# Graph layer on one core: one sixth of each row's dot product over ScalarE and GpSimd, and adj loaded in units of two row tiles

**Trace summary.** How to read it: one execution, slowest core, us unless ns; L and a number is a source line. 1 busy time by engine, 2 the same in 40 slices (tenths; PEclk the granted TensorE clock), 3 DMA queues, 4 the chain that set the end, 5 groups by cost and what they waited for, 6 DMA issues and landing times.

```text
span 639.0 us, 7232 instructions
## 1 busy us (share of the span) xinstructions
PE 554.3 (87%) x2112; PEld 379.1 (59%) x2112; DVE 607.9 (95%) x818; ACT 141.4 (22%) x411; POOL 14.5 (2%) x14
## 2 busy tenths in 40 slices
PE   0689999999989899888998888889888899999996
PEld 0566666666666566565665556566555666666664
DVE  7999999999989899898998989899898999999998
ACT  3542212222121122121221221221211221222121
POOL 0071000000000000000000000000000000000000
PEclk9899999999989999999999999989999999999999
DMA  9999999999999999999999999999999999999997
GB/s 374 440 410 418 446 427 431 431 437 429 431 437 441 425 431 444 426 443 431 422 444 423 431 443 423 434 432 434 431 444 428 428 433 429 421 427 429 428 426 315
DMA packets 11847, 272.70 MB, mean 427 GB/s; under 512 B 1472, under 2 KB 1600, under 8 KB 3776
## 3 DMA queue, kind: packets, MB, share of 16 engines
q1 hardware_dynamic: 11120, 271.78, 99.1%
q10 hardware_dynamic: 720, 0.85, 0.4%
HBM read 270.53 MB, written 2.10 MB: 427 GB/s over the span
## 4 chain that ended last, share of the span: by engine, by line
DMA 40%; PE 33%; DVE 19%; issue 6%; DVEq 1%; ACT 0%; SPq 0%
DMA adj_rows<-adj 39%; PE gram L326 33%; DVE adj_rows L273 15%; DVE h L247 1%; DVE squares L234 1%; DVE total L228 1%; DVEq L273 1%; DVE hilo L257 1%; DMA base<-x 1%; DVE hilo L256 0%; DVE h L229 0%; ACT hT L401 0%; DVEq L282 0%; PE gram L338 0%; DVE rstd L242 0%
## 5 line engine op out<-in xcount | busy, mean ns | idle before, releaser
L273 DVE SCALAR_TENSOR_TENSOR adj_rows<-adj_rows,gram 128x1536 f32<-128x1536 f32 (+1 forms) x384 | 577.2, 1572 | 24.0 <-PE gram L326 13.5
L326 PE MATMUL gram<-hT,weights 128*128 128x512 f32 x2048 | 543.2, 409 | 56.9 <-DVE adj_rows L273 54.0
L326 PEld LDWEIGHTS gram<-hT,weights 128*128 128x128 f32 x2048 | 369.8, 190 | 229.3 <-DVE adj_rows L273 158.3
L405 ACT CAST weights<-hT 128x128 fp32r (+1 forms) x64 | 27.5, 429 | 344.8 <-PE gram L326 330.6
L439 ACT ACTIVATE unread<-partial 128x6 f32 (+1 forms) x63 | 13.2, 209 | 113.5 <-DVE adj_rows L273 113.4
L273 DVE DVE_READ_ACCUMULATOR adj_rows<-adj_rows,gram (+1 forms) x384 | 31.6, 82 | 0.0
L338 PE MATMUL gram<-ident,hilo 128*128 128x128 f32 x64 | 11.6, 344 | 22.6 <-DVE hilo L257 21.9
L407 ACT CAST weights<-hT 64x128 fp32r (+1 forms) x64 | 28.4, 444 | 0.7
L406 ACT CAST weights<-hT 64x128 fp32r (+1 forms) x64 | 28.3, 443 | 0.7
L338 PEld LDWEIGHTS gram<-ident,hilo 128*128 128x128 f32 x64 | 9.3, 178 | 25.0 <-issue 17.5
L443 ACT ACTIVATE base<-base,outer (+1 forms) x63 | 22.0, 349 | 7.2
(11 more groups left out here) (19 smaller groups left out, 8.1 us busy)
## 6 DMA issues: line engine op xcount, KB each, us to landing
adj_rows<-adj SPq DMA_DIRECT2D x22, 6144.0 KB, 24.8
adj_rows<-adj SPq DMA_DIRECT2D x21, 4096.0 KB, 25.6
adj_rows<-adj SPq DMA_DIRECT2D x18, 2048.0 KB, 25.3
out<-base SPq DMA_DIRECT2D x1, 1792.0 KB, 31.1
adj_rows<-adj SPq DMA_DIRECT2D x1, 1536.0 KB, 26.1
adj_rows<-adj SPq DMA_DIRECT2D x1, 1280.0 KB, 28.9
base<-x SPq DMA_DIRECT2D x3, 256.0 KB, 3.9
base<-x ACTq DMA_DIRECT2D x3, 256.0 KB, 4.2
```

Of the source, the lines that this page charges most:

```text
L273: return nc.vector.scalar_tensor_tensor(out=a, in0=a, scalar=-R_CONST, in1=products, op0=ALU.mult, op1=ALU.mult, accum_out=accum)
L326: ins = nc.tensor.matmul(out_j, weights[:, k % 2, s, :], hT[:, c + j:c + j + BANK], start=(s == 0), stop=(s == 1))
L405: nc.scalar.copy(weights[:, r % 2, 0, :], rows[:, b, r, :])
```

**Old kernel.**

- time, median of 3: 640.13 us (639.98 to 640.17)
- profiled execution: 640.8 us, span 639.0 us
- VectorE busy: 607.9 us (95%)
- TensorE busy: 554.3 us (87%), mean granted clock 0.986
- ScalarE, GpSimd busy: 141.4 us, 14.5 us
- DMA: 272.70 MB, mean 427 GB/s
- adj loads in the main rounds: 6144 KB x22 and 4096 KB x21
- loads of x, 256 KB, issue to landing: 3.9 us (SyncE's queue)

**Computes.**

```python
h = jnp.maximum(_layernorm(x, axis=-1), 0.0)       # x: 8192 x 64 f32
Ax = adj @ h                                       # adj: 8192 x 8192 f32
outer = 0.01 * jnp.sum(h * Ax, axis=1, keepdims=True)
return x + (1.0 - 0.1 * h - outer)
```

**Change tried.** Piece 2 of each row tile (1024 columns) leaves VectorE: ScalarE copies its products from PSUM to SBUF, GpSimd multiplies them with adj, and ScalarE scales and sums them. VectorE's last piece of a row tile waits for GpSimd's product. adj comes in two units of two whole row tiles (8192 KB), in round 1 in single row tiles, and again by pieces in the last eight row tiles, where the last one has three loads in place of four. In the prologue the roots and reciprocals are taken for two quarters at once.

```diff
-    UNITS = [(0, 3), (3, 3), (6, 2)]
-    LATE = [(i, n) for i in (1, 2) for n in (0, 1)]
-    MR = NI - 3
...
+    SIDE = 2
+    VP = NP - 1
...
-    TAIL = [HALVES] * (2 * SLOTS - 1) + [[sum(PIECES[:2]), sum(PIECES[2:4]), PIECES[4], PIECES[5]]]
+    TAIL = [HALVES] * (2 * SLOTS - 1) + [[HALVES[0], sum(PIECES[3:5]), PIECES[5]]]
...
+        def side(t):
+            return hilo[:, t % 2, :, :, :].rearrange("p t s d -> p (t s d)")
...
-            def halves_used(b, i, halves):
-                sp.wait_ge(gram_used, (b * RB + i - 1) * RP + halves * (NP // 2))
+            def rows_used(b, i, rows):
+                sp.wait_ge(gram_used, (b * RB + i - 1) * (SLOTS * VP) + rows * VP)
             def load_late(b, i, n):
                 begin, halves = UNITS[n]
-                halves_used(b, i, begin + 1)
+                rows_used(b, i, begin // 2 + 1)
                 c = begin * HC
-                sp.dma_start(adj_rows[:, c:c + HC],
-                             adj_v[b, :, i * SLOTS * N + c:i * SLOTS * N + c + HC]).then_inc(early_loaded[b * RB + i, n], 16)
-                halves_used(b, i, begin + halves)
-                load(b, i, n, 1)
+                sp.dma_start(adj_rows[:, c:c + N],
+                             adj_v[b, :, i * SLOTS * N + c:i * SLOTS * N + c + N]).then_inc(early_loaded[b * RB + i, n], 16)
+                rows_used(b, i, (begin + halves) // 2)
...
-            for b, i in ((0, 1), (1, 0)):
-                load_late(b, i, 0)
-                load_late(b, i, 1)
-                halves_used(b, i, 2 * SLOTS)
-                load(b, i, 2)
-            load_round(1, 1)
-            with sp.Fori(2, NB - 2) as b:
+            load_late(0, 1, 0)
+            load_late(0, 1, 1)
+            with sp.Fori(1, NB - 1) as b:
                 for i in range(RB):
                     load_round(b, i)
-            load_round(NB - 2, 0)
-            for k in range(SLOTS):
-                halves_used(NB - 2, 1, 2 * k + 2)
-                sp.dma_start(adj_rows[:, k * N:(k + 1) * N],
-                             adj_v[NB - 2, :, (SLOTS + k) * N:(SLOTS + k + 1) * N]).then_inc(row_loaded[k], 16)
             for r in range(R):
                 k = r % SLOTS
-                halves_used(NB - 1, r // SLOTS, 2 * k + 2)
+                rows_used(NB - 1, r // SLOTS, k + 1)
...
+            def side_product(i, k):
+                c, w = piece_columns(SIDE)
+                pool.wait_ge(gram_used, i * (SLOTS * VP) + (k * VP + 2))
+                pool.wait_ge(gram_copied, i * SLOTS + (k + 1))
+                a = adj_rows[:, k * N + c:k * N + c + w]
+                nc.gpsimd.tensor_tensor(side(k), a, side(k), ALU.mult).then_inc(side_multiplied, 1)
             for q in range(NQ):
                 nc.gpsimd.tensor_scalar(h[:, q, :, :], h[:, q, :, :], -B_CONST, F_CONST,
                                         ALU.mult, ALU.add).then_inc(decay_ready, 1)
                 pool.wait_ge(decay_ready, q + 1)
                 b_q = base[:, q * QB:(q + 1) * QB, :].rearrange("p b (r d) -> p (b r) d", r=R)
                 nc.gpsimd.tensor_tensor(b_q, b_q, h[:, q, :, :], ALU.add).then_inc(base_ready, 1)
+                side_product(0, q)
+            with pool.Fori(1, NI) as i:
+                for k in range(SLOTS):
+                    side_product(i, k)
...
+                    if u != SIDE:
+                        if u == NP - 1:
+                            dve.wait_ge(side_multiplied, i * SLOTS + (k + 1))
+                        dve.wait_ge(gram_ready, i * RP + (k * NP + u + 1))
+                        c, w = piece_columns(u)
+                        sum_columns(k, c, w, partial[:, i * SLOTS + k, u:u + 1]).then_inc(gram_used, 1)
...
+                for u in (3, 4):
+                    pe.wait_ge(gram_used, i * (2 * VP) + (k * VP + u - 2))
                     gram_piece(k, u)
+                pe.wait_ge(gram_copied, i * 2 + (k + 1))
+                gram_piece(k, 5)
             def first_half(i, k):
                 pe.wait_ge(weights_ready, i * 2 + (k + 1))
...
+            def copy_products(t, k):
+                c, w = piece_columns(SIDE)
+                act.wait_ge(gram_ready, t * NP + (k * NP + SIDE + 1))
+                nc.scalar.copy(side(k), gram[:, c % (BANKS * BANK):c % (BANKS * BANK) + w]).then_inc(gram_copied, 1)
+            def sum_side(b, r):
+                act.wait_ge(side_multiplied, b * R + (r + 1))
+                nc.scalar.activation(side(r), side(r), ACT.Copy, scale=-R_CONST,
+                                     accum_out=partial[:, b * R + r, SIDE:SIDE + 1]).then_inc(side_summed, 1)
+                act.wait_ge(side_summed, b * R + (r + 1))
             def finish(b, r):
-                act.wait_ge(gram_used, b * (R * NP) + (r + 1) * NP)
+                sum_side(b, r)
+                act.wait_ge(gram_used, b * (R * VP) + (r + 1) * VP)
```

More of the change, by code:

```diff
@@ L28, in gnn_layer @@
     HC = N // 2
-    UNITS = [(0, 3), (3, 3), (6, 2)]
-    LATE = [(i, n) for i in (1, 2) for n in (0, 1)]
-    MR = NI - 3
+    UNITS = [(0, 4), (4, 4)]
+    LATE = [(1, 0), (1, 1)]
     BANK = 512
@@ L100, in bank @@
             return gram[:, b * BANK:(b + 1) * BANK]
+        def side(t):
+            return hilo[:, t % 2, :, :, :].rearrange("p t s d -> p (t s d)")
         x_loaded = [sem(f"x_loaded{q}") for q in range(NQ)]
         unit_loaded = [sem(f"unit_loaded{n}") for n in range(len(UNITS))]
-        row_loaded = [sem(f"row_loaded{k}") for k in range(SLOTS)]
         piece_loaded = [[sem(f"piece_loaded{k}_{j}") for j in range(max(len(TAIL[k]), len(TAIL[k + SLOTS])))]
@@ L125, in gnn_layer @@
         gram_used = sem("gram_used")
+        gram_copied = sem("gram_copied")
+        side_multiplied = sem("side_multiplied")
+        side_summed = sem("side_summed")
         outer_ready = sem("outer_ready")
@@ L141, in load @@
                              adj_v[b, :, i * SLOTS * N + c:i * SLOTS * N + end]).then_inc(unit_loaded[n], 16)
-            def halves_used(b, i, halves):
-                sp.wait_ge(gram_used, (b * RB + i - 1) * RP + halves * (NP // 2))
+            def rows_used(b, i, rows):
+                sp.wait_ge(gram_used, (b * RB + i - 1) * (SLOTS * VP) + rows * VP)
             def load_late(b, i, n):
                 begin, halves = UNITS[n]
-                halves_used(b, i, begin + 1)
+                rows_used(b, i, begin // 2 + 1)
                 c = begin * HC
-                sp.dma_start(adj_rows[:, c:c + HC],
-                             adj_v[b, :, i * SLOTS * N + c:i * SLOTS * N + c + HC]).then_inc(early_loaded[b * RB + i, n], 16)
-                halves_used(b, i, begin + halves)
-                load(b, i, n, 1)
+                sp.dma_start(adj_rows[:, c:c + N],
+                             adj_v[b, :, i * SLOTS * N + c:i * SLOTS * N + c + N]).then_inc(early_loaded[b * RB + i, n], 16)
+                rows_used(b, i, (begin + halves) // 2)
+                load(b, i, n, 2)
             def load_round(b, i):
                 for n, (begin, halves) in enumerate(UNITS):
-                    halves_used(b, i, begin + halves)
+                    rows_used(b, i, (begin + halves) // 2)
                     load(b, i, n)
@@ L234, in sum_squares, with invert @@
                 nc.vector.reduce_sum(squares[:, q, :], sq(q), AX.X).then_inc(squares_summed, 1)
[L236 to L243, removed]
+            def invert(j):
+                dve.wait_ge(std_ready, j + 1)
+                dve.wait_ge(squares_summed, 2 * j + 2)
+                pair = slice(2 * j, 2 * j + 2)
+                y, t = rstd[:, pair, :], newton[:, pair, :]
+                chain(nc.vector.reciprocal(y, std[:, pair, :]))
+                chain(nc.vector.scalar_tensor_tensor(out=t, in0=squares[:, pair, :], scalar=D * EPS, in1=y,
                                                      op0=ALU.add, op1=ALU.mult))
@@ L246, in normalise @@
                 chain(nc.vector.scalar_tensor_tensor(out=t, in0=t, scalar=1.5, in1=y, op0=ALU.subtract, op1=ALU.mult))
+            def normalise(q):
                 chain(nc.vector.scalar_tensor_tensor(out=h[:, q, :, :], in0=h[:, q, :, :], scalar=0.0,
-                                                     in1=over_features(t), op0=ALU.min, op1=ALU.mult))
+                                                     in1=over_features(newton[:, q, :]), op0=ALU.min, op1=ALU.mult))
                 for k in range(PARTS):
@@ L262, in _ @@
             sum_squares(0)
[L263 to L268, removed]
+            sum_squares(1)
+            centre(2)
+            invert(0)
+            normalise(0)
+            centre(3)
+            sum_squares(2)
+            sum_squares(3)
+            normalise(1)
+            invert(1)
+            normalise(2)
+            normalise(3)
             def sum_columns(k, c, w, accum):
@@ L281, in sum_row_tile @@
                             dve.wait_ge(unit_loaded[n], i * 16 + 16)
[L282 to L287, removed]
+                    if u != SIDE:
```

(39 more changed lines are left out.)

**Effect.** New time over old: 1.0411, so slower.

| | before | after |
|---|---|---|
| median | 639.98 us (639.87 to 640.17, 5 runs) | 666.73 us (663.48 to 668.34, 5 runs) |
| profiled execution, span | 640.8 us, 639.0 us | 666.73 us, 664.9 us |
| VectorE busy | 607.9 us | 540.5 us |
| TensorE mean granted clock | 0.986 | 0.935 |
| DMA, mean over the span | 427 GB/s | 410 GB/s |

The change makes the kernel slower: the ratio is 1.0411 (95% interval 1.0396 to 1.0425), 26.7 us. VectorE lost 67 us of work as meant. The bytes moved are the same 272.7 MB; they come more slowly. Ratios and intervals here are taken from fast runs alone, where a run more than 1.5% above the fastest of its kernel counts as slow; medians are of all runs.

What follows compares the result with a forecast made beforehand. The prediction took transfers to bound the kernel: 640.1 - 2.0 (larger requests) + 0.7 (start) + 0.7 (coarser last loads) - 1.0 (VectorE further caught up at the end) = 638.5 us, range 634.5 to 649.

Steps and rivals of the forecast that it cites:

- the kernel is bound by its transfers: Middle and near the end: all DMA engines busy at 434 and 428 GB/s; a row tile transfers in 9.7 us, VectorE needs 9.0.
- VectorE's relief buys nothing by itself: Every row tile: the 1.14 us (73 us in all) leaving VectorE are off the path and buy almost nothing by themselves.
- GpSimd and ScalarE fit in beside it: Piece 2 of each row tile: GpSimd's 2.4 us and ScalarE's copy of about 1 us fit beside TensorE's pace.
- two units leave just enough slack: Rounds of pairs: use of 16 to 17 us plus 2 us round trip fits 19.3 us of transfer, slack 0.3 to 1.3.
- The duration of a pair: Rounds of pairs: TensorE sets the pace at 8.5 us per row tile, so a pair takes 16 to 17 us.
- The lead that a request needs: Rounds of pairs: a round trip of 2 us, estimated from the last small store (637.0 us) and the span's end (639.0 us).
- the strongest way to the other side: Two units lack slack: 0.4 us of idle DMA engines in each of some 27 units, about 650 us; slower overall given 0.38.
- requests of 64 KB per partition move data a little faster: Estimated 435 to 436 GB/s: 1.5 us off the middle, 0.5 us where single row tiles near 500 to 540 us become pairs.
- the start costs 0.7 us: Start: first new request waits for a whole row tile, near 45 us instead of 40.26 us, about 0.7 us lost.
- the end comes out even: End: the last row tile's coarser loads cost about 0.7 us; VectorE further caught up wins 1.0 us.

**Why the prediction was wrong.**

**That the kernel is bound by its transfers, and that VectorE's relief buys nothing by itself.** Right. With the side path kept and the old loads put back the kernel took 639.97 us against 639.91 us before, although VectorE had 68 us less to do and waited 62.4 us for data.

**That GpSimd and ScalarE fit in beside it.** Right. GpSimd's product took 2.41 us, VectorE's instructions kept their 1.75 us, ScalarE's copy took 1.01 us, and no wait of VectorE ended with GpSimd.

**That two units leave just enough slack: a pair used up in 16 to 17 us, 2 us of round trip, 19.3 us of transfer.** This is the step that failed, and it is the main cause of the measured outcome. A pair of row tiles is asked for only when both are used up, and by then nothing but the other pair is under way. With the same pairs waited for, but each row tile asked for as soon as its own place was free, the kernel took 640.3 us instead of 666.7: the late requests account for all of the loss. The two units alone, without the work on ScalarE and GpSimd, took 678.0 us, so it is not that work that costs the time. Two terms in the slack were too small:

- The duration of a pair. After a short wait it was as forecast: 16.5 us from landing (294.07 us) to the next request (310.54 us). After a long wait, from landing (315.7 us) to the next request (334.3 us), it was 18.6 us, not 16 to 17. The prediction took TensorE's 8.5 us per row tile from a kernel whose clock stood at 0.986, and did not ask what the new, longer waits would do to it. After a pause of 5.6 us the clock was at 0.50, and 32 matmuls took 10.1 us instead of 7.9. With half of the matmuls left out, so that TensorE could not set the pace at either clock, the time fell to 655.3 us (648.1 to 658.0), with pairs of 16.2 us. So TensorE's pace, slow clock included, had to do with 11 (by the median) to 15 us (by the ratio, 1.0176) of the 27.
- The lead that a request needs. A request with nothing or next to nothing under way landed 21.9 to 22.0 us after it was issued, 2.5 to 2.6 us more than its transfer. But in the kernel with half the matmuls, leads of 3.2 and 3.3 us before the landing of the running pair were enough once and too little the next time, and 11 to 15 us of loss stayed. A lead of 5.2 us (request at 310.54 us, landing at 315.69 us) was enough. So 2 us, read off a small store, was no safe figure. The Trainium skill, page "DMA: Bandwidth & Descriptors", section "Anatomy of one DMA — SWDGE (gpsimd) path", puts the fixed part of one transfer at about 2.0 us, on another issuing path; here 2.5 to 2.6 us was measured on SyncE's queue, and a lead of 3.3 us did not always keep the engines fed.

In the trace the two follow on each other: the gap lengthens VectorE's wait (5.3 us), the clock falls in it, and the slow stretch makes the next request late. No run changed the clock alone, so this loop is read off the trace and not shown by itself. Lost were 2.1 us in each round of four row tiles, twelve times, and somewhat more in the first two.

**That the strongest way to the other side is a missing slack, 0.4 us in each of 27 units, about 650 us.** The mechanism was named rightly and sized too small: it was 2.1 us in every second of 24 units, over 1.0 us a unit on average.

**That requests of 64 KB per partition move data a little faster, 1.5 and 0.5 us.** At most faintly seen. Pairs that followed on each other landed 19.3 us apart in the kernel after (315.69 to at the latest 334.97 us) and 19.4 us apart when asked for as single row tiles. Up to 0.1 us for each of 24 pairs is the size that was forecast, and it did not show in the time. (The 428 GB/s from which the term was read belong to halves of row tiles, 16 KB per partition: those alone are asked for from 537.84 us on.)

**That the start costs 0.7 us.** Right. The first request came at 44.70 us, as forecast (near 45), and over the first 80 us the rate was 413 GB/s against 417, which is 0.8 us.

**That the end comes out even (0.7 us lost by coarser loads of the last row tile, 1.0 us won by VectorE).** Open. The last data still set the end (VectorE waits 0.2 to 0.6 us for each of three of the last loads), and no run took this part by itself.

What stays open is how the 11 to 15 us divide between the slow clock and the rest of TensorE's pace: the attempt to hold the clock up with extra matmuls took 673.9 us and left pauses of 3.3 to 4.8 us, and slow stretches followed all the same. Open too is why a lead of about 3 us is enough one time and not another.

**What to carry to other kernels.**

In a kernel bound by transfers, what counts is not how many units lie on chip but how much is queued behind the running transfer when a place comes free. Ask for each part as soon as that part is free, even where the consumer waits for more. If only one unit can be queued, the consumer's time plus the round trip must stay under the unit's transfer time with room to spare (here leads of about 3 us failed in six cases of sixteen in one kernel). The consumer's time is to be taken with TensorE at its lower clock after a long wait: here 32 matmuls took 10.1 us instead of 7.9 after a wait of over 5 us, just when the data was there.

**What the runs showed of the hardware.**

- The need for lead time was not sharp. With half of the matmuls left out, two requests for 8 MB with 3.2 and 3.3 us to the landing of the running transfer differed by 1.7 us in when they landed (19.7 and 21.4 us after it). With the two units alone and all matmuls, all eleven requests with leads of 2.7 to 3.3 us from 150 us on were in time (19.3 to 19.7 us after the pair before).
- TensorE pauses of 2.1 us were followed by full speed in some places (7.86 us for 32 matmuls after 2.12 us) and by a slower block in others (9.23 us after 2.18 us, with a granted clock of 0.66 over its first 5 us), in the kernel that asks for single row tiles. Every pause of 3.1 to 5.8 us in that kernel and in the changed one was followed by a slower block (32 matmuls in 9.1 to 10.1 us, 64 in 18.2 us).
- Neither a granted clock of 0.95 nor 55.6 us of VectorE waiting for data moved the time of the kernel that asks for single row tiles (640.29 us).
